# Two-layer transformer on 8 cores: matmuls on the identity in TensorE's waits, matmuls on ones as its first work, and bias rows spread from a tile of full height

## The chip, the cores and the metric

One Trainium2 chip, 8 cores, each running the same program on its own sequence of the batch, without any exchange between cores. The metric is the device time of one execution on the slowest core, in microseconds. Below, TensorE is called PE, VectorE DVE, ScalarE ACT, GpSimd POOL and SyncE SP, as the profile does. TensorE has two clock levels here, 1.2 and 2.4 GHz; the profile gives the granted clock of a stretch as a share of full speed (0.50 or 1.00).

## The reference

Layer 0 has cross attention and a feed-forward part, layer 1 has self attention (causal, rotary), cross attention (rotary) and a feed-forward part. x is 512x256 per core, the context 64x256, 16 heads of 16, feed-forward width 1024, all fp32.

```python
# layer 0
q, k, v = x @ Wq + bq, inp @ Wk + bk, inp @ Wv + bv
x = x + softmax(q k^T / 4) v @ Wo + bo
x = x + gelu(x @ W1 + b1) @ W2 + b2
# layer 1
h = ln1(x);  q, k = rope((h @ sa_wq + sa_bq) / 4), rope(h @ sa_wk + sa_bk)
x = x + softmax(causal(q k^T)) (h @ sa_wv + sa_bv) @ sa_wo + sa_bo
h = ln2(x);  the same with keys and values from the context, no mask
x = x + gelu(ln3(x) @ fc1_w + fc1_b) @ fc2_w + fc2_b
```

## The kernel before

The 512 tokens of a core are two halves of 256 (h = 0, 1), each of two tiles of 128 (i = 0, 1). The work is cut into named steps such as ("heads", l, h, i), the projection of tile i of half h in layer l. A planner (class Plan, lines 457 to 778) knows each step's parts (engine and cost, KINDS), its inputs and the buffers it holds, and lays down, once, in which order every engine takes its steps; each engine then runs its own fixed program in order, and waits on semaphores where an input isn't there yet. So on PE, whatever comes after a waiting step waits too. The order of the loads on SP is written out in LOADS (line 81): wq0, few_rows, ident, x0, ctx, and so on.

Steps that matter below, all on PE: "spread" (line 1045) turns a bias row into a 128-row tile: it multiplies a column of the identity, broadcast to a stationary of 5 rows x 128 columns, with few_rows (5x256). Five such fp32 matmuls are PE's first work; each appears in the trace as two instructions. "heads" of layer 0 comes next and needs turned_lo, the low part of x0, from DVE. "turn", "qflip", "kflip", "shift" and "tokens" are transposes against ident; "cpeak", "cscore", "cweigh" are the cross attention's products; "rows" is the output projection; "up" and "down" are the feed-forward part. Matmuls with high and low parts (fp32r) are written by the helper mm at line 1025. The first instructions of DVE are memsets (lines 1416 to 1422), and its first wait for PE's result is much later.

All matmuls write one of eight PSUM banks; a step waits (readers_before) until the last readers of its bank are through.

Of the kernel before, what the change touches and what calls it, by code (L numbers as in the profile page):

```python
# [21 lines left out]
P = 128  # L22
# [73 lines left out]
COLS = {"b10": 0, "b11": 8}  # L96
N_COLS = 16

POOL_UNITS = {"bank": 8, "probs": 6, "raw": 2, "sine": 1, "split": 2, "key": 1, "hid": 4, "stage": 4,
              "out_t": 1, "heads_out": 1, "feed": 1, "max_row0": 2, "max_row1": 2}  # L100

# [2 lines left out]
KINDS = {  # L104
    "const": [("sp", 0.48), ("lat", 0.65), ("dma", 0.1), ("lat", 0.9)],
    "fetch": [("sp", 0.48), ("lat", 0.65), ("dma", 0.9), ("lat", 0.9)],
    "clear_split": [("pool", 0.95)], "clear_kctx": [("dve", 1.1)], "clear_vals": [("dve", 0.5)],
    "clear_keys": [("pool", 3.5)],
    "spread": [("pe", 0.86), ("dve", 0.6)],
# [35 lines left out]
              "norm2": 0.9, "norm3": 0.9, "behind": 0.9, "ctx_cos": 0.2, "ctx_sin": 0.3, "rope_cos": 0.2,  # L145
              "rope_sin": 0.3}

PE_TIME = {"ckeys": 0.87, "cvals": 0.87, "fold": 0.81, "cweigh": 0.48}

OTHERS = {  # L150
    ("spread", "act"): [("pe", 0.86), ("act", 0.48)],
# [96 lines left out]
    ("up", (2, 1)): 262.5, ("values", (1, 0)): -2374.3, ("values", (1, 1)): -183.2, ("var", (1, 0)): 1638.8,  # L248
    ("var", (1, 1)): -219.4, ("var", (2, 0)): -20.9, ("var", (2, 1)): -250.5, ("var", (3, 0)): -11.9,
    ("var", (3, 1)): 55.0, ("weigh", (1, 0)): -25.9, ("weigh", (1, 1)): -5494.3, ("weighed", (1, 0)): 303.8,  # L250
    ("weighed", (1, 1)): -107.5, ("wload", "co1"): -208.3, ("wload", "cq1"): 707.1, ("wload", "w20"): 211.8,
# [6 lines left out]
}  # L258
NUDGE = {
    ("aggr", 1, 0): 1.1, ("aggr", 1, 1): 3.4, ("aggr", 2, 0): 63.5, ("base", 0, 0): 46.5, ("base", 1, 1): -57.6,  # L260
# [196 lines left out]
class Plan:  # L457
# [7 lines left out]
    def add(self, step, deps=(), follows=None, **holds):  # L465


        self.steps.append(step)
        self.deps[step] = list(deps)
        self.holds[step] = holds  # L470
        self.follows[step] = [follows] if follows else []

    def bank(self, step, *engines, deps=(), follows=None, **holds):
        self.add(step, deps, follows, bank=[(e, step) for e in engines], **holds)

    def lay_down(self):
        add, bank = self.add, self.bank
        for name in CONSTS:
            add(("const", name), [("norm", 1, h, i) for h in range(HALVES) for i in range(TPH)] if name == "norm3" else [])
        for h in range(HALVES):  # L480
            add(("fetch", h))
        add(("clear_split",))
        for l in range(3):
            if l in CROSS_LAYERS:
                add(("clear_kctx", l))
            add(("clear_vals", l))
        for name in SPREADS:
            x = ("spread", name)
            bank(x, last_engine(x), deps=[("const", "few_rows"), ("const", "ident")])
        for l in CROSS_LAYERS:  # L490
            n = l // 2
            bank(("ckeys", l), "dve", deps=[("const", "ctx"), ("const", f"ck{n}"), ("const", "ctx_rows1") if n else ("spread", "ctx0")])
            if l:
                add(("csine", l), [("ckeys", l), ("const", "ctx_cos"), ("const", "ctx_sin")])
                add(("crope", l), [("csine", l)])
                add(("cadd", l), [("crope", l)])
            add(("csplit", l), [("cadd", l) if l else ("ckeys", l), ("clear_split",)], key=[("pe", ("cflip", l))])
            bank(("cflip", l), "act", "dve", deps=[("csplit", l), ("clear_kctx", l), ("const", "ident")])
            bank(("cvals", l), "dve", deps=[("const", "ctx"), ("const", f"cv{n}"), ("const", "ctx_rows1") if n else ("spread", "ctx0"), ("clear_vals", l)])
        for w in WEIGHTS:  # L500
            for j in range(N_PIECES[w]):
                last = [(last_engine(("wsplit", w, j)), ("wsplit", w, j))]
                add(("wload", w, j), stage=last)
                over = {"w11": [("up", 0, h, FC - 1) for h in range(HALVES)],
                        "w21": [("down", 0, h, FC - 1) for h in range(HALVES)],
                        "cq1": [("heads", 1, h, i) for h in range(HALVES) for i in range(TPH)],
                        "co1": [("values", h) for h in range(HALVES)]}.get(w, [])
                add(("wsplit", w, j), [("wload", w, j)] + over)
        early = [("rows", 0, h, i) for h in range(HALVES) for i in range(TPH)] + [("cflip", 2), ("cvals", 2)]
        for p in range(2):  # L510
            add(("clear_keys", p), early)
        for l in range(3):
            for h in range(HALVES):
                self.attention(l, h)
                if l != 1:
                    self.ffn(l, h)
# [279 lines left out]
def build(nc, d):  # L796
    plan = Plan()

    with ExitStack() as ctx:
        def sb(name, shape, dt=F32, c=ctx):  # L800
            return c.enter_context(nc.sbuf_tensor(name, shape, dt))

        def hi_lo(name, shape, c=ctx):
            return [sb(f"{name}_{x}", shape, F32R, c) for x in ("hi", "lo")]
# [6 lines left out]
        W = {}  # L811
        with ExitStack() as c:
            W["wq0"], W["wo0"] = (hi_lo(n, [P, KT, D], c) for n in ("wq0", "wo0"))
            row_q0, few_rows = sb("row_q0", [P, D], c=c), sb("few_rows", [len(FEW_ROWS), D], c=c)
            ctx_t = sb("ctx_t", [P, KT, 2, S], c=c)
            ctx_w = {n: sb(f"ctx_{n}", [P, KT, D], c=c) for n in CTX_W}
            ctx_rows = sb("ctx_rows", [P, len(CTX_ROWS), D], c=c)
            ctx_cos, ctx_sin = sb("ctx_cos", [P, 8], c=c), sb("ctx_sin", [P, 2, 8], c=c)
            key_raw = {l: sb(f"key_raw{l}", [P, D], c=c) for l in CROSS_LAYERS}
            key_sin = sb("key_sin", [P, D], c=c)  # L820
            kctx = {0: sb("kctx0", [P, PAIRS, 2 * S], F32R, c)}
            vctx = {0: sb("vctx0", [P, PAIRS, VW], c=c)}
# [39 lines left out]
        stats, moments, inv_std = (sb(n, [P, NT, w]) for n, w in (("stats", 6), ("moments", 2), ("inv_std", 1)))  # L862
        gelu = [sb(f"gelu{i}", [P, TH]) for i in range(POOL_UNITS["hid"])]
        hid = [hi_lo(f"hid{i}", [P, TH]) for i in range(POOL_UNITS["hid"])]
        banks = [ctx.enter_context(nc.psum_tensor(f"bank{i}", [P, 512], F32)) for i in range(POOL_UNITS["bank"])]


# [11 lines left out]
        def end_of(engine, step):  # L879

            return done[engine, step[0]], plan.position[engine, step]
# [16 lines left out]
        def readers_before(pool, step):  # L898

            return [end_of(e, old) for e, old in plan.previous[pool, step]]  # L900
# [62 lines left out]
        def _(sp):  # L963
            sp = Once(sp)

            for step in plan.program["sp"]:
                kind = step[0]
                if kind == "const":
# [2 lines left out]
                        "ident": lambda: (ident[:], d["ident"]),  # L971
                        "ctx": lambda: (ctx_t[:].rearrange("p a b c -> p (a b c)"), d["ctx"]),
                        "cols": lambda: (cols[:], d["cols"]),
                        "few_rows": lambda: (few_rows[:], d["few_rows"]),
                        "rows_late": lambda: (rows_bc[:, 0:N_LATE_ROWS, :].rearrange("p a b -> p (a b)"),
                                              d["rows"]),
                        "ctx_rows1": lambda: (ctx_rows[:, 2:4, :].rearrange("p a b -> p (a b)"), d["ctx_rows"][:, 2 * D:]),
# [6 lines left out]
                        "rope_cos": lambda: (rope_cos[:].rearrange("p a b -> p (a b)"), d["rope_cos"]),  # L984
                        "rope_sin": lambda: (rope_sin[:].rearrange("p a b c -> p (a b c)"), d["rope_sin"]),
                    }.get(name, lambda: (ctx_w[name][:].rearrange("p k n -> p (k n)"), d[name][0]))()
                    if name == "norm3":
                        for end in latest(*[end_of("dve", ("norm", 1, h, i)) for h in range(HALVES) for i in range(TPH)]):
                            sp.wait_ge(*end)
# [29 lines left out]
        def _(pe):  # L1019
# [22 lines left out]

            for step in plan.program["pe"]:
                kind = step[0]
                if kind == "spread":
                    pe.wait_ge(const_loaded["few_rows"], 16)
                    pe.wait_ge(const_loaded["ident"], 16)
                    for read in readers_before("bank", step):
# [2 lines left out]
                    for n in range(n_rows):  # L1051
                        at = first + n
                        last = mm(bank_of(step)[:, n * D:(n + 1) * D],
                                  ident[0:len(FEW_ROWS), at:at + 1].to_broadcast([len(FEW_ROWS), P]), few_rows[:],
                                  n == 0, n == n_rows - 1)
                elif kind == "ckeys":
                    name = f"ck{step[1] // 2}"
# [338 lines left out]
        def _(dve):  # L1396
# [11 lines left out]
            for step in plan.program["dve"]:  # L1408
                kind = step[0]
                src = bank_of(step) if ("bank", step) in plan.unit else None  # L1410
                if ("act", step) in plan.position:
                    dve.wait_ge(*end_of("act", step))
                if src is not None and ("pe", kind) in done:
                    dve.wait_ge(*end_of("pe", step))
                if kind == "clear_kctx":
                    last = nc.vector.memset(kctx[step[1]][:].bitcast(F32), 0.0)
                elif kind == "clear_vals":

# [460 lines left out]
```

## Time and profile before

| | |
|---|---|
| median of 3 runs | 209.17 us (197.56, 209.17, 210.51) |
| the profiled execution | 197.94 us |
| its span on the slowest core (core 3) | 196.3 us |
| spans of the 8 cores | 189.5 (core 6) to 196.3 us |
| granted TensorE clock, mean of a core | 0.957 (core 3) to 1.000 (core 6) |
| busy, core 3 | PE 173.6, DVE 138.3, ACT 117.0, POOL 74.5 us |

The profiled execution agrees with the shortest of the three runs; two of the three took some 12 us longer, and no profile of them is shown. The span is the time from a core's first to its last instruction; 1.6 us of the 197.94 lie outside it. A matmul's duration in the trace includes the time its last results need to come out, so the rate of a dense stretch is read from the distance of starts.

### The profile page before, as it was taken

The page shows a single profiled execution, that of the slowest core. Times are in us where ns is not written, and L with a number is a line of the kernel's source. Part 1 is how long each engine was busy: PE and PEld are TensorE (multiplying, and loading weights), DVE is VectorE, ACT ScalarE, POOL GpSimd, SP SyncE. Part 2 cuts the span into 40 slices and gives each one's busy share as a digit, 9 for nine tenths or more (in the row PEclk, how much of TensorE's full clock was granted, in tenths as well). Part 3 has the DMA queues.
Part 4 walks back from the last instruction along what each step waited for, and adds up shares of the span by engine and source line. Part 5 has one row for each costly group of instructions (what it writes and reads, how often), then busy time and mean ns, then how long its engine had stood idle before and what let it go on. Part 6 is the DMA issues. An engine that isn't in the chain of part 4 may idle for free.

```text
span 196.3 us, 3968 instructions; the slowest of 8 cores (189.5 to 196.3 us)
## 1 busy us (share of the span) xinstructions
PE 173.6 (88%) x1450; PEld 149.1 (76%) x1450; DVE 138.3 (70%) x383; ACT 117.0 (60%) x248; POOL 74.5 (38%) x96
## 2 busy tenths in 40 slices
PE   0999986989999994998799999998948987999992
PEld 0789854679999993996667777776928754999992
DVE  4358954697178898899799997716994677586321
ACT  3359557865635469668887569794425528715440
POOL 4219840123873104386168212639611002321240
PEclk9999998799999998799699999999985999999999
DMA  5978694784000010303011000000000000000101
GB/s 88 271 200 233 172 187 140 196 231 144 3 0 0 3 53 0 107 7 103 15 53 48 2 2 6 0 3 0 0 5 2 0 3 3 0 2 3 53 0 53
DMA packets 7500, 11.75 MB, mean 60 GB/s; under 512 B 1493, under 2 KB 2874, under 8 KB 7482
## 3 DMA queue, kind: packets, MB, share of 16 engines
q1 hardware_dynamic: 7482, 11.51, 21.8%
q8 instruction: 11, 0.18, 0.4%
q14 instruction: 7, 0.06, 0.1%
HBM read 10.89 MB, written 0.52 MB: 58 GB/s over the span
## 4 chain that ended last, share of the span: by engine, by line
PE 71%; DVE 13%; ACT 4%; DMA 4%; issue 4%; SPq 2%; POOL 1%; DVEq 0%
PE bank L1025 59%; PE bank L1145 6%; DVE bank L1609 4%; PE bank L1103 3%; DMA stage<-in_wq 3%; SPq L793 2%; DVE neg_max L1601 2%; DMA ident<-in_ident 1%; ACT kstack L1354 1%; PE bank L1186 1%; PE bank L1248 1%; DVE neg_max L1609 1%; ACT turned_hi L1325 1%; DVE turned_lo L1503 1%; DVE heads_out L1623 1%
## 5 line engine op out<-in xcount | busy, mean ns | idle before, releaser
L1367 ACT ACTIVATE probs<-bank 128x512 f32<-128x512 f32 x56 | 29.2, 604 | 8.9 <-PE bank L1025 8.7
L1609 DVE CUSTOM_DVE_ANT_0 bank<-bank,behind 128x256 f32<-128x256 f32 (+3 forms) x64 | 29.1, 521 | 0.0
L1391 ACT ACTIVATE gelu<-bank,cols 128x256 f32<-128x256 f32 x32 | 15.1, 475 | 22.1 <-PE bank L1025 22.1
L1788 POOL TENSOR_SCALAR_AFFINE_SELECT probs<-probs 128x256 f32<-128x256 f32 (+1 forms) x24 | 11.9, 504 | 24.1 <-ACT probs L1367 23.6
L1781 POOL TENSOR_TENSOR hid_lo<-gelu,hid_hi 128x256 fp32r<-128x256 f32 x13 | 9.8, 751 | 25.8 <-ACT hid_hi L1391 12.9
L1025 PE MATMUL bank<-turned_hi,up_w_hi 128*128 128x256 f32 x64 | 18.5, 289 | 0.1
L1025 PE MATMUL bank<-down_w_hi,hid_hi 128*128 128x256 f32 x64 | 18.2, 285 | 0.0
L1025 PE MATMUL bank<-turned_hi,up_w_lo 128*128 128x256 f32 x64 | 18.1, 282 | 0.0
L1025 PE MATMUL bank<-turned_lo,up_w_hi 128*128 128x256 f32 x64 | 18.1, 282 | 0.0
L1025 PE MATMUL bank<-down_w_hi,hid_lo 128*128 128x256 f32 x64 | 18.0, 282 | 0.0
L1025 PE MATMUL bank<-down_w_lo,hid_hi 128*128 128x256 f32 x64 | 17.9, 280 | 0.0
L1145 PE MATMUL bank<-ident,split 128*128 128x128 f32 x96 | 14.4, 293 | 2.1 <-DVE key_split L1578 2.0
L1325 ACT ACTIVATE turned_hi<-bank 128x256 fp32r<-128x256 f32 x28 | 10.3, 392 | 8.4 <-PE bank L1103 8.3
L1025 PEld LDWEIGHTS bank<-qstack,kstack 128*128 128x128 f32 x96 | 12.3, 189 | 3.6 <-issue 3.2
L1025 PE MATMUL bank<-qstack,kstack 128*128 128x256 f32 (+1 forms) x96 | 14.5, 291 | 0.6 <-ACT kstack L1354 0.5
L1145 PEld LDWEIGHTS bank<-ident,split 128*128 128x128 f32 x96 | 12.0, 152 | 3.7 <-DVE key_split L1578 2.5
L1503 DVE TENSOR_TENSOR turned_lo<-bank,turned_hi 128x256 fp32r<-128x256 f32 x28 | 11.2, 415 | 4.7 <-ACT turned_hi L1325 4.6
L1025 PE MATMUL bank<-kstack,qstack 128*128 128x256 f32 (+3 forms) x64 | 13.7, 343 | 0.0
L1025 PEld LDWEIGHTS bank<-turned_hi,up_w_hi 128*128 128x128 f32 x64 | 12.2, 190 | 0.4 <-DVE turned_lo L1503 0.3
L1643 DVE TENSOR_TENSOR hid_lo<-gelu,hid_hi 128x256 fp32r<-128x256 f32 x19 | 8.4, 442 | 5.5 <-ACT hid_hi L1391 5.1
L1025 PEld LDWEIGHTS bank<-turned_lo,up_w_hi 128*128 128x128 f32 x64 | 12.2, 191 | 0.0
L1025 PEld LDWEIGHTS bank<-turned_hi,up_w_lo 128*128 128x128 f32 x64 | 12.2, 191 | 0.0
(157 smaller groups left out, 496.1 us busy)
## 6 DMA issues: line engine op xcount, KB each, us to landing
stage<-in_w SPq DMA_DIRECT2D x16, 256.0 KB, 4.3
rows_bc<-in_rows SPq DMA_DIRECT2D x1, 896.0 KB, 7.8
norm_rows<-in_norm SPq DMA_DIRECT2D x3, 256.0 KB, 4.6
stage<-in_wq SPq DMA_DIRECT2D x2, 256.0 KB, 4.3
stage<-in_x SPq DMA_DIRECT2D x2, 256.0 KB, 5.8
ctx_ck<-in_ck SPq DMA_DIRECT2D x2, 256.0 KB, 5.4
stage<-in_wo SPq DMA_DIRECT2D x2, 256.0 KB, 4.7
stream<-in_x SPq DMA_DIRECT2D x2, 256.0 KB, 4.9
```

The costliest lines, as they stand in the source:

```text
L793: return self.engine.dma_start(into, source)
L1025: return nc.tensor.matmul(out, stationary, moving, start=start, stop=stop, **kw)
L1103: last = nc.tensor.transpose(out[:, k * P:(k + 1) * P], src[:, k * P:(k + 1) * P], ident[:])
L1145: last = nc.tensor.transpose(out[:, n * P:(n + 1) * P], src[:, at:at + 2, :, :].rearrange("p h s e -> p (h s e)"), ident[:])
L1325: last = nc.scalar.activation(turned[h][0][:, :, i * P:(i + 1) * P], src[:, 0:D].rearrange("p (k n) -> p k n", k=KT), ACT.Copy)
L1367: last = nc.scalar.activation(probs[u][:], src[:], ACT.Exp, scale=SCALE)
L1391: last = nc.scalar.activation(into[:], src[:, 0:TH], ACT.Gelu_apprx_tanh, bias=col("b11" if l else "b10", c))
L1503: last = nc.vector.tensor_tensor(turned[h][1][:, :, at], src[:, 0:D].rearrange("p (k n) -> p k n", k=KT), turned[h][0][:, :, at].bitcast(F ...
L1609: last = nc.vector.tensor_tensor_reduce(scores, scores, behind[:, T - n_keys:], -1.0, 3e38, ALU.add, ALU.min, neg_max[h][:, i, 4 * g + j:4 ...
L1643: last = nc.vector.tensor_tensor(hid[u][1][:], gelu[u][:], hid[u][0][:].bitcast(F32), ALU.subtract)
L1781: last = nc.gpsimd.tensor_tensor(hid[u][1][:], gelu[u][:], hid[u][0][:].bitcast(F32), ALU.subtract)
L1788: last = nc.gpsimd.affine_select(out=t, in_=t, compare_op=ALU.is_ge, fill=0.0, base=0, pattern=[[0, len(entries)], [1, P]], channel_multip ...
```

## The change

There are three parts. FILL names 17 steps and a number for each, 51 in all; before such a step, PE waits for ident and for the bank, and then issues that many fp32 matmuls of ident with ident (128x128 by 128x128) into the step's own bank, ahead of the step's waits for its data. A new step "warm" is the first on DVE (a memset of a 128x1 tile to one, then a memset of few_rows to zero) and the first on PE (four fp32 matmuls of 128x128 by 128x256, both operands broadcast from that tile, WARM_UPS). And few_rows becomes a tile of 128 rows of which the load fills the first five, so that the spreads multiply 128 rows instead of 5; the load of few_rows waits on SP for the two memsets. The planner's cost of "warm" is 0.001 us, and the orders of all other steps stay as they were.

```diff
+FILL = {
+    ("cpeak", 0, 1, 0, 1): 4, ("cscore", 0, 1, 0): 3, ("cweigh", 2, 1, 0): 2, ("cweigh", 2, 1, 1): 2,
+    ("heads", 0, 0, 0): 6, ("heads", 2, 1, 1): 4, ("qflip", 1, 0, 1, 0): 4, ("qflip", 1, 1, 1, 0): 4,
+    ("rows", 2, 0, 0): 1, ("shift", 1, 0, 2): 1, ("shift", 2, 0, 0): 3, ("shift", 2, 1, 0): 1,
+    ("turn", "a", 0, 0, 0): 1, ("turn", "a", 2, 0, 1): 1, ("turn", "f", 2, 0, 0): 2, ("turn", "x", 1, 1, 0): 7,
+    ("turn", "x", 2, 1, 0): 5,
+}
+    "warm": [("dve", 0.001), ("pe", 0.001)],
+WARM_UPS = 4
...
+        bank(("warm",), "pe")
...
-            row_q0, few_rows = sb("row_q0", [P, D], c=c), sb("few_rows", [len(FEW_ROWS), D], c=c)
+            row_q0, few_rows = sb("row_q0", [P, D], c=c), sb("few_rows", [P, D], c=c)
...
-                        "few_rows": lambda: (few_rows[:], d["few_rows"]),
+                        "few_rows": lambda: (few_rows[0:len(FEW_ROWS), :], d["few_rows"]),
...
+                    if name == "few_rows":
+                        sp.wait_ge(*end_of("dve", ("warm",)))
...
-                if kind == "spread":
+                if step in FILL:
+                    pe.wait_ge(const_loaded["ident"], 16)
+                    for read in readers_before("bank", step):
+                        pe.wait_ge(*read)
+                    for _ in range(FILL[step]):
+                        mm(bank_of(step)[:, 0:P], ident[:], ident[:], True, True)
+                if kind == "warm":
+                    pe.wait_ge(*end_of("dve", step))
+                    for read in readers_before("bank", step):
+                        pe.wait_ge(*read)
+                    for _ in range(WARM_UPS):
+                        last = mm(bank_of(step)[:, 0:D], warm_tile[:].to_broadcast([P, P]), warm_tile[:].to_broadcast([P, D]),
+                                  True, True)
+                elif kind == "spread":
...
-                                  ident[0:len(FEW_ROWS), at:at + 1].to_broadcast([len(FEW_ROWS), P]), few_rows[:],
+                                  ident[:, at:at + 1].to_broadcast([P, P]), few_rows[:],
...
+                if kind == "warm":
+                    nc.vector.memset(warm_tile[:], 1.0)
+                    last = nc.vector.memset(few_rows[:], 0.0)
```

## Rows read from the trace of the kernel before

**Rows 1.** Cores view: span of each core and its mean granted clock

```profile
core 3: 196.3 us, clock 0.957
...
core 6: 189.5 us, clock 1.000
core 7: 195.6 us, clock 0.965
```

**Rows 2.** The page: the granted clock in 40 slices of the span

```profile
PEclk9999998799999998799699999999985999999999
```

**Rows 3.** The page: the chain that ended last, by engine

```profile
PE 71%; DVE 13%; ACT 4%; DMA 4%; issue 4%; SPq 2%; POOL 1%; DVEq 0%
```

**Rows 4.** Timeline, core 3, first 10 us: start, duration, engine, line, operation

```profile
1.25 0.43 SPq L793 DMA_DIRECT2D few_rows<-in_few_rows  x1
...
1.39 0.91 DVE L1416 MEMSET kctx<- 128x1024 f32 x1 [0.16 <-issue]
...
4.48 4.60 PE L1025 MATMUL bank<-few_rows,ident 5*128 5x256 f32 x10 [4.48 <-DMA ident<-in_ident]
...
8.27 0.69 DVE L1468 TENSOR_TENSOR turned_lo<-stage,turned_hi 128x512 fp32r<-128x512 f32 x1 [2.14 <-ACT turned_hi L1304]
...
9.40 0.41 PE L1025 MATMUL bank<-wq_lo,turned_hi 128*128 128x256 f32 x1
...
9.61 0.41 PE L1025 MATMUL bank<-wq_hi,turned_lo 128*128 128x256 f32 x1
```

**Rows 5.** Windows, core 3: stretch, length, busy per engine, PEclk, DMA share, GB/s

```profile
4.00:9.00 5.00, 4.52 (x10) 3.15 (x10) 1.12 (x2) 1.95 (x4) 1.26 (x1) 1.00 0.90 239
9.00:12.70 3.70, 3.70 (x16) 3.50 (x16) 1.83 (x4) 1.67 (x4) 1.28 (x1) 1.00 0.76 206
...
77.50:81.00 3.50, 3.50 (x20) 3.50 (x18) 2.67 (x5) 1.94 (x4) 1.24 (x1) 0.51 0.23 71
...
91.20:94.60 3.40, 1.93 (x14) 1.21 (x12) 3.40 (x24) 3.36 (x8) 0.54 (x1) 1.00 0.48 154
...
145.80:149.20 3.40, 2.03 (x9) 1.50 (x8) 2.04 (x5) 1.01 (x2) 0.74 (x1) 0.50 0.04 10
149.20:152.60 3.40, 3.40 (x18) 3.40 (x17) 1.79 (x5) 2.49 (x5) 0.72 (x1) 0.50 0.00 0
```

**Rows 6.** Windows, core 6: the place that rows 5 show at 91.20:94.60

```profile
87.60:91.00 3.40, 1.91 (x13) 1.21 (x12) 3.40 (x23) 3.36 (x8) 0.54 (x1) 1.00 0.51 154
```

**Rows 7.** Timeline, core 3, PE: five of the waits before FILL steps, and the end

```profile
75.63 0.44 PE L1103 MATMUL bank<-ident,feed 128*128 128x128 f32 x2 [1.71 <-DVE feed L1497]
...
94.96 1.11 PE L1145 MATMUL bank<-ident,split 128*128 128x128 f32 x4 [0.99 <-DVE key_split L1578]
...
143.49 0.44 PE L1103 MATMUL bank<-ident,feed 128*128 128x128 f32 x2 [1.18 <-DVE feed L1497]
...
158.32 0.39 PE L1186 MATMUL bank<-ident,neg_max 128*16 128x128 f32 x2 [0.32 <-DVE neg_max L1601]
...
164.42 0.67 PE L1025 MATMUL bank<-probs,vctx 64*32 64x256 f32 x16 [0.31 <-ACT probs L1367]
...
192.51 0.28 PE L1025 MATMUL bank<-down_w_hi,hid_lo 128*128 128x256 f32 x1
```

**Rows 8.** Timeline, core 6, PE: the same places, and the last two matmuls

```profile
73.07 0.44 PE L1103 MATMUL bank<-ident,feed 128*128 128x128 f32 x2 [1.71 <-DVE feed L1497]
...
138.81 0.44 PE L1103 MATMUL bank<-ident,feed 128*128 128x128 f32 x2 [1.18 <-DVE feed L1497]
...
151.47 0.39 PE L1186 MATMUL bank<-ident,neg_max 128*16 128x128 f32 x2 [0.32 <-DVE neg_max L1601]
...
185.55 0.28 PE L1025 MATMUL bank<-down_w_lo,hid_hi 128*128 128x256 f32 x1
185.66 0.28 PE L1025 MATMUL bank<-down_w_hi,hid_lo 128*128 128x256 f32 x1
```

**Rows 9.** Chain in order of time, core 3: its one long DMA piece

```profile
25.02 5.52 DMA stage<-in_wq
```

More of the change, by code:

```diff
@@ L146 @@
               "rope_sin": 0.3}
-PE_TIME = {"ckeys": 0.87, "cvals": 0.87, "fold": 0.81, "cweigh": 0.48}
+WARM_UPS = 4
+PE_TIME = {"warm": 0.001, "ckeys": 0.87, "cvals": 0.87, "fold": 0.81, "cweigh": 0.48}
 OTHERS = {
@@ L249 @@
     ("var", (1, 1)): -219.4, ("var", (2, 0)): -20.9, ("var", (2, 1)): -250.5, ("var", (3, 0)): -11.9,
-    ("var", (3, 1)): 55.0, ("weigh", (1, 0)): -25.9, ("weigh", (1, 1)): -5494.3, ("weighed", (1, 0)): 303.8,
-    ("weighed", (1, 1)): -107.5, ("wload", "co1"): -208.3, ("wload", "cq1"): 707.1, ("wload", "w20"): 211.8,
[6 rows of a table removed]
+    ("var", (3, 1)): 55.0, ("warm", ()): 3000.0, ("weigh", (1, 0)): -25.9, ("weigh", (1, 1)): -5494.3,
+    ("weighed", (1, 0)): 303.8, ("weighed", (1, 1)): -107.5, ("wload", "co1"): -208.3, ("wload", "cq1"): 707.1,
[6 rows of a table added]
 }
@@ L864, in build @@
         hid = [hi_lo(f"hid{i}", [P, TH]) for i in range(POOL_UNITS["hid"])]
+        warm_tile = sb("warm_tile", [P, 1])
         banks = [ctx.enter_context(nc.psum_tensor(f"bank{i}", [P, 512], F32)) for i in range(POOL_UNITS["bank"])]
@@ L1412, in _ @@
                     dve.wait_ge(*end_of("act", step))
-                if src is not None and ("pe", kind) in done:
+                if src is not None and ("pe", kind) in done and kind != "warm":
                     dve.wait_ge(*end_of("pe", step))
-                if kind == "clear_kctx":
+                if kind == "warm":
+                    nc.vector.memset(warm_tile[:], 1.0)
+                    last = nc.vector.memset(few_rows[:], 0.0)
+                elif kind == "clear_kctx":
                     last = nc.vector.memset(kctx[step[1]][:].bitcast(F32), 0.0)
```

12 rows, old and new, of the table LEAN are left out of this document.

## The prediction

> **What bounds the kernel now.** I read the view of all cores first. The eight cores do the same work, yet core 6 needs 189.5 us and core 3 196.3 us [rows 1], and what goes with the span is the mean granted clock: 1.000 against 0.957. With a clock of 0.50 in its low stretches, a core's time there is 2 x (1 - mean) x span: 16.9 us on core 3, 13.7 us on core 7, none on core 6. The page's line of the clock shows where: four dips on core 3, near 35, 80, 95 and 145 to 150 us [rows 2]. The chain that ended last runs over PE for 71% of the span [rows 3], so PE's speed is worth its time almost everywhere.
>
> Next the windows. The dip at 77.5 us lasts about 3.5 us, and so does every other but the last, which lasts twice as long: at 145.8 the engine is busy for 2.03 of 3.40 us at 0.50 and stays there, then for all of 3.40 at 0.50, and only then is back [rows 5]. 13.7 us on core 7 are four such stretches (one, one, two), 16.9 on core 3 are five. Ahead of a dip PE is half idle: 1.93 of 3.40 us busy at 91.2 [rows 5]. That isn't enough to tell who drops: core 6 is busy for 1.91 of 3.40 us at the same place and keeps 1.00 [rows 6]. So the waits there are near to what brings a dip about, and small differences in time part the cores.
>
> Then the timelines of cores 3 and 6, for what a dip costs. The same instruction stands at 75.63 and 73.07 (core 3 is 2.56 late), at 143.49 and 138.81 (4.68 late), at 158.32 and 151.47 (6.85 late); the last matmuls at 192.51 and 185.66 (6.85) [rows 7, 8]. The two dips in the middle cost 4.68 - 2.56 = 2.12 us, so 1.06 each, and the double one 6.85 - 4.68 = 2.17 us.
>
> Last the start. The column of the clock shows 1.00 from the beginning, but that is only because no clock record is older: starts of 256-column matmuls are 0.21 us apart at 9.40 [rows 4] and 0.11 at the end [rows 8], so the array is at 1.2 GHz there. PE had by then been busy with the spreads for 4.52 of 5.00 us [rows 5], which did not lift the clock; they use 5 of the 128 rows. On core 3 it rises at about 12.7, after 3.7 us of full-height matmuls.
>
> **What the change does to the start.** Two memsets go ahead of DVE's others. One of 1024 columns takes 0.91 us [rows 4], so 256 columns take about 0.25, the small one less; DVE had been free from 0.87, and so SP's load of few_rows, which now waits, leaves at about 1.3 instead of 1.25 [rows 4]. Behind it on SP stand all loads, ident and x0 first: 0.1 us later at most, taken as 0.1. DVE's own memsets behind are 0.3 us late and nobody waits for them before PE's first result.
>
> PE starts at about 1.3 with 8 instructions of fp32 with 256 columns. The ten spreads of this size took 4.60 us, 0.46 each at the low clock [rows 4], so they take at most 3.7 us and end by 5.0. The spreads could start at 4.48, so they lose up to 0.5. From 77.5 on, 3.50 us of full-height work at the low clock brought it back [rows 5]; if it comes as soon here, that is at about 5, and I take 4.5 and 7.5 as the ends. The spreads, 4.6 us at the low clock and 2.3 at the high one, then end between 7.3 and 8.6. Behind them are six matmuls with ident, 12 instructions of 128 columns: half of 0.46 for the columns and half again for the clock is 0.115 each, 1.4 us together. So the layer-0 heads can start between 8.7 and 10.0, where they started at 9.02; they also wait for turned_lo, which is there at 8.27 + 0.69 = 8.96 [rows 4] and now 0.1 later. The start of the heads therefore stays where it is, at about 9.1. What is won is the stretch from there to 12.7, where PE was busy without a gap for 3.70 us at half speed [rows 5]: 1.85 us at most. The cover is thin here: should the clock come late, the six matmuls stand on the path.
>
> Whether this reaches the end is a question to the loads: the chain has one DMA piece, 5.52 us from 25.02 [rows 9]. Its load is issued on SP behind the row of maxima, which PE's work sets, so it moves forward with PE, but 206 to 239 GB/s are moving by then [rows 5] and it may not land as much earlier. Bounds 0 and 1.85; I take 1.5: the 1.85 less the 0.1 of the later loads and 0.25 for the DMA, since the larger part of the chain is PE's.
>
> **What the fills cost.** 45 matmuls are left, 90 instructions of 0.115 us, 0.23 a matmul: 10.4 us more of PE. They stand in waits that PE has anyway: 7 (1.61 us) in 1.71, 4 (0.92) in 0.99, 5 (1.15) in 1.18, 1 (0.23) in 0.32, and 2 (0.46) in 0.31 [rows 7]. The last is 0.15 over, but a wait is counted from when the last result is out, 0.28 us after a start, while the next matmul may start after 0.11 [rows 8]; those 0.17 us make it fit. The twelve other sites I take as fitting as well; 0.15 at each is 1.8 us, the bound above. Below there is no gain but by the clock. Only the step itself is behind them on PE, and its data come from DVE or ACT at a time that the fills don't touch. The banks they write are free by then: the step would have had to wait for the same readers.
>
> **What they give.** With the waits filled, PE is busy for some 3.1 of 3.4 us where it was for 1.93 (1.93 + 5 x 0.23). No dip, so core 3 gets back 2.12 + 2.17 = 4.3 us, and of its first dip, near 35 us, about another 1.06 (7 matmuls stand ahead of it, 1.6 us). All of the idle stretches before the four dips have a fill.
>
> **Sum.** Core 3: 197.94 - 1.5 - 1.06 - 4.3 = 191.1. Core 7, which hadn't the first dip, has 195.6 - 1.5 - 4.3 = 189.8 of span, and with the 1.6 us outside it 191.4. The slowest core counts: 191.4 us, 6.5 less than the profiled 197.94, or 3.3%. The median of the three runs shown, 209.17, is 11.2 us above that execution; if a median after the change falls on such a run, it is 191.4 + 11.6 (209.17 - 197.56) = 203.0, without the change having done it.
>
> **Rivals.**
> - *One core still dips.* There are eight cores, and the one that keeps the double dip sets the time: 191.4 + 2.2 = 193.6. For it: cores 3 and 6 part with the same busy time [rows 5, 6]. Against it: both get 1.2 us more of it. 0.17.
> - *The gain of the start is lost in the loads.* 191.4 + 1.5 = 192.9. 0.13.
> - *Only the start gains.* A product of the identity with itself is nearly all zeros and may not hold the clock: 197.94 - 1.5 = 196.4. Nothing in the trace shows such a product; the transposes multiply data. 0.10.
> - *Made-up work neither lifts nor holds the clock: slower.* Then PE runs 3.7 us of ones, 4.6 of spreads and 2.8 of ident (twice 1.4) at the low clock from 1.3, and the heads start at 12.4 instead of 9.02: 3.4 us. Three later fills of 4 (1.84 at the low clock) stand in or at low stretches, over their waits by some 0.7 each. 197.94 + 3.4 + 2.1 = 203.4. It decides if the heads' matmuls are still 0.21 apart and start after 10.5. Against it: full-height work did lift the clock from 77.5 on [rows 5]. 0.05.
> - *More work on PE pulls a whole die down.* The clocks here are 0.50 or 1.00 in every stretch I read, and no die stands out [rows 1]. The only price in the runs is the 11.6 us between the shortest and the median: 203.0. It decides if the cores of one die show a lower clock than the other's over long stretches. 0.03. The Trainium skill (TensorE: Matmul & The Clock Gate, Part 1) has such a rule: with three or more cores of a die in dense matmuls, a limit on the current takes the die to 13/16 of the clock, and operands of all zeros or ones don't set it off. By that rule the ones and the near-zero identity would not bring it about, though a clock that stays up might; this profile shows no stretch at 0.81.
>
> **How the numbers follow.** The forecast has 0.52. From like to like, a change under 2% (4 us), about what a measurement can tell, is "same": only-the-start, and shares of the others where a dip stays on several cores, 0.2 in all; over 2% faster is 0.72; slower 0.08, the last two rivals. The forecast's own range is 189.0 (start worth 1.85 and half a core's spread better) to 193.5 (start nothing, fills 0.6 over). The range of all reaches from 188.5 to 203.5: the upper end takes in the rivals up to the slow ones, and the case that the median is one of the long runs, to which I give 2 in 10.
>
> **What would show it.** Right: the page's clock line at 9 throughout; starts of the first heads matmuls 0.11 apart, at about 9.1; no idle before turn, qflip and shift at the fill sites, and their steps at the same distance from each other as on core 6 (65.7 us from the first to the second row of rows 8); spans of all cores between 187 and 190. Wrong: clock digits below 9 behind the fill sites; a heads start past 10; ident matmuls more than 0.12 apart, which would push the steps; the DMA piece behind 25 us grown by what PE gained.

## The result, and the profile after

| | before | after |
|---|---|---|
| runs, us | 197.56, 209.17, 210.51, 198.23 | 191.73, 191.25, 192.10, 191.20 |
| median, us | 203.7 | 191.49 |
| profiled execution, us | 197.94 | 191.73 |
| its span on the slowest core, us | 196.3 (core 3) | 190.1 (core 1) |
| spans of the 8 cores, us | 189.5 to 196.3 | 187.2 to 190.1 |

The change makes the kernel faster: 0.968 [0.963, 0.973] of the time before, or 3.2% less. That is less than the two medians suggest, since the ratio leaves out the two long runs of before. 191.4 us was forecast.

First the page of after, its lines of PE, of the granted clock and of the chain, and the group of the instructions that the fills added:

```profile
PE   7999998799999999998899999998999999999992
...
PEclk9999999999999999999999999999999999999999
...
PE 60%; DMA 13%; DVE 11%; issue 5%; ACT 4%; POOL 4%; SPq 1%; POOLq 0%; DVEq 0%
...
L1038 PE MATMUL bank<-ident 128*128 128x128 f32 x102 | 14.5, 278 | 0.0
```

The clock's four dips of [rows 2] are gone. 102 instructions are the 51 fills. PE's share of the chain has fallen from 71% [rows 3] to 60%, and DMA's has grown from 4% to 13%: a larger part of the time now hangs on loads.

The view of all cores of after:

```profile
core 1: 190.1 us, clock 1.000
...
core 3: 189.4 us, clock 1.000
...
core 7: 188.9 us, clock 0.996
```

Core 3 and core 7 of [rows 1] had 0.957 and 0.965. The cores now lie within 2.9 us of each other, where they lay within 6.8.

Windows of after, core 3, the stretch that answers to 91.20:94.60 of [rows 5]; then its timeline, with the start and one pair of fill sites:

```profile
87.90:91.30 3.40, 2.82 (x22) 2.48 (x22) 3.40 (x22) 3.36 (x8) 0.38 (x1) 1.00 0.50 154
```

```profile
0.86 0.06 DVE L1442 MEMSET warm_tile<- 128x1 f32 x1 [0.86 <-PEq L1900]
0.95 0.27 DVE L1443 MEMSET few_rows<- 128x256 f32 x1
...
1.25 0.43 SPq L803 DMA_DIRECT2D few_rows<-in_few_rows  x1
1.27 3.78 PE L1038 MATMUL bank<-warm_tile 128*128 128x256 f32 x8 [1.27 <-DVE few_rows L1443]
...
4.85 2.49 PE L1038 MATMUL bank<-few_rows,ident 128*128 128x256 f32 x10
7.17 1.50 PE L1038 MATMUL bank<-ident 128*128 128x128 f32 x12
...
7.83 0.69 DVE L1497 TENSOR_TENSOR turned_lo<-stage,turned_hi 128x512 fp32r<-128x512 f32 x1 [1.75 <-ACT turned_hi L1330]
...
8.57 0.39 PE L1038 MATMUL bank<-wq_hi,turned_hi 128*128 128x256 f32 x1
...
8.80 0.28 PE L1038 MATMUL bank<-wq_lo,turned_hi 128*128 128x256 f32 x1
...
8.91 0.28 PE L1038 MATMUL bank<-wq_hi,turned_lo 128*128 128x256 f32 x1
...
71.35 1.73 PE L1038 MATMUL bank<-ident 128*128 128x128 f32 x14
73.22 0.44 PE L1129 MATMUL bank<-ident,feed 128*128 128x128 f32 x2
...
138.96 0.44 PE L1129 MATMUL bank<-ident,feed 128*128 128x128 f32 x2
...
185.59 0.28 PE L1038 MATMUL bank<-down_w_hi,hid_lo 128*128 128x256 f32 x1
```

The window shows PE busy for 2.82 us where it was for 1.93 (some 3.1 were forecast), and the clock at 1.00. In the timeline the ten spreads take 2.49 us instead of 4.60 [rows 4], and the first heads matmuls start 0.11 apart instead of 0.21. At 71.35 seven fills fill a wait that [rows 7] show as 1.71 us of idle time, and the step behind them carries no wait any more. From it to the next of its kind is 138.96 - 73.22 = 65.74 us, the same as on core 6 before, which had no dip (138.81 - 73.07 in [rows 8]).

Where the 6.9 us of core 3 went can be read off two marks on PE, the start of the first matmul of "up" in layer 0 and that of the last matmul. Means over the cores of the profiled execution, in us, from their timelines:

| | before | after |
|---|---|---|
| the granted clock rises to 1.00 | 13.4 (12.0 to 15.6) | 5.4 (4.5 to 7.0) |
| first heads matmul | 9.11 | 8.62 |
| first "shift" | 21.46 | 19.35 |
| first "up" | 40.48 | 38.96 |
| from first "shift" to first "up" | 19.0 | 19.6 |
| from there to the last matmul | 150.3 on five cores, 149.2 and 148.6 on cores 2 and 4, 146.0 on core 6 | 145.8 on all eight |

The start is ahead by 2.1 us at first "shift" and by 1.5 at first "up". Cores 2 and 4 of before lack one of the middle dips. On core 3 first "up" went from 42.22 to 39.79 (2.4) and the rest from 150.3 to 145.8 (4.5).

### The profile page after: what moved, and what is told of

Its sections match the earlier page's. It is cut to its first block, busy times and chain, and to the rows that moved or that the text cites. A ratio compares the mean times of both kernels' runs of the same rounds, so it can differ in the third digit from the quotient of the medians.

```text
span 190.1 us, 4185 instructions; the slowest of 8 cores (187.2 to 190.1 us)
## 1 busy us (share of the span) xinstructions
PE 179.7 (95%) x1560; PEld 156.1 (82%) x1560; DVE 138.0 (73%) x385; ACT 116.6 (61%) x248; POOL 74.8 (39%) x96
## 4 chain that ended last, share of the span: by engine, by line
PE 60%; DMA 13%; DVE 11%; issue 5%; ACT 4%; POOL 4%; SPq 1%; POOLq 0%; DVEq 0%
PE bank L1038 52%; DMA stage<-in_wq 4%; DVE bank L1638 4%; DMA stage<-in_w 3%; PE bank L1171 3%; DMA stage<-in_wo 3%; DMA ctx_sin<-in_ctx_sin 2%; PE bank L1129 2%; DVE neg_max L1630 2%; POOL wo_lo L1733 1%; ACT kstack L1380 1%; PE bank L1212 1%; DMA qstack<-max_row 1%; DVE neg_max L1638 1%; PE bank L1274 1%
## 5 line engine op out<-in xcount | busy, mean ns | idle before, releaser
L1038 PE MATMUL bank<-turned_hi,up_w_hi 128*128 128x256 f32 x64 | 18.5, 289 | 0.2 <-DVE turned_lo L1532 0.2
L1038 PE MATMUL bank<-turned_hi,up_w_lo 128*128 128x256 f32 x64 | 18.1, 283 | 0.0
L1038 PE MATMUL bank<-turned_lo,up_w_hi 128*128 128x256 f32 x64 | 18.1, 282 | 0.0
L1038 PE MATMUL bank<-ident 128*128 128x128 f32 x102 | 14.5, 278 | 0.0
L1038 PEld LDWEIGHTS bank<-ident 128*128 128x128 f32 x102 | 12.8, 191 | 1.3 <-issue 1.2
L1171 PE MATMUL bank<-ident,split 128*128 128x128 f32 x96 | 13.3, 277 | 0.3
L1171 PEld LDWEIGHTS bank<-ident,split 128*128 128x128 f32 x96 | 10.7, 141 | 2.1 <-DVE split L1604 0.9
```

What stands on the lines that cost most here:

```text
L1038: return nc.tensor.matmul(out, stationary, moving, start=start, stop=stop, **kw)
L1171: last = nc.tensor.transpose(out[:, n * P:(n + 1) * P], src[:, at:at + 2, :, :].rearrange("p h s e -> p (h s e)"), ident[:])
```

## The experiments

They ran on three chips, each beside the kernel before: on the first (before: 197.59 us) the parts of the change, on the second (197.12) the fills of five rows, of zeros, the earlier load and the change once more, on the third (198.12) the doubled fills, the five rows without the six fills and the earlier load without the change. "Rest" is the time from first "up" to the last matmul; marks are means over the cores of the profiled execution.

**The fills without the start** (the fills before the layer-0 heads left out too)

```diff
 # the kernel before, plus
+FILL = { ... the change's table without ("heads", 0, 0, 0): 6 ... }
+                if step in FILL:
+                    ... the change's waits and ident matmuls ...
```

> The kernel before with the fills alone (45 of the 51 matmuls; the six ahead of the first heads belong to the start and are left out). Theory: the two parts add. The fills hold the clock: rows of the clock at 9 from 39 us on, the distance from the first 'up' matmul of layer 0 to the end is 149.6 us on every core as after the change (it was 154.1 on core 3 and 149.8 on core 6 before), the start stays at the low clock until 12 to 15 us, and the time is 191.5 + 1.5 = 193.0 us. Rival (a quick start alone moves the waits, the fills do nothing): dips near 80, 95 and 145 stay and the time is 197.9 us.

Measured: 194.15 us, 0.985 [0.977, 0.994]. The rest is 145.81 on the four cores of die 0 (the expectation counts it to the end of the span, 3.8 us later), and the mean of first "up" is 40.28, where before had 40.48. So the fills bring the whole 4.5 us of the rest and cost nothing ahead of it; from first "shift" to first "up" it is 18.57, since the early dip of cores 3 and 4 is gone too. The total is over a microsecond above what was expected, and the cores and one window of core 4 (columns as in [rows 5]) show why:

```profile
die 0 (median of its cores): 189.9 us, clock 0.999
die 1 (median of its cores): 191.9 us, clock 0.982
```

```profile
47.20:54.20 7.00, 7.00 (x55) 7.00 (x54) 1.52 (x4) 3.79 (x10) 6.25 (x4) 0.81 0.00 0
```

Die 1 ran for 16.7 to 19.9 us at a granted clock of 0.81, in three stretches: one in each feed-forward part and one at the change from layer 0 to layer 1. Its rest is 147.2 to 147.6.

**The start without the fills**

```diff
-FILL = { ... }
+FILL = {("heads", 0, 0, 0): 6}
```

> The change without 45 of its 51 fills: ones first, spreads of full height, the six matmuls ahead of the first heads. Theory: the clock is up by 5 to 7 us, the first 'up' matmul comes 1.5 us earlier than before, the dips near 80, 95 and 145 stay on most cores and cost 4.3 us: 191.5 + 4.3 = 195.8 us to 196.4 us. Rival (the start does it all): no dips, 191.5 us.

Measured: 195.47 us, 0.990 [0.984, 0.995]. First "up" is at 38.74 in the mean, as with the whole change, and the rest is 146.7 to 150.9: the dips are back on all eight cores. The marks add: the fills give the rest its 4.5 us, the start gives first "up" its 1.5. The totals agree with that within their intervals: 0.985 x 0.990 = 0.975, and the change has 0.968 and 0.972 in its two comparisons. The same window on this kernel's core 4:

```profile
45.30:52.10 6.80, 6.80 (x53) 6.80 (x53) 1.51 (x4) 3.79 (x10) 6.05 (x4) 0.81 0.00 0
```

So 0.81 occurs on this chip without any fill behind the start; the fills aren't its cause. The kernel before probably has it there too, though no trace of it on this chip was kept: over its seven runs the mean clock goes down to 0.937 on die 1 and not below 0.956 on die 0.

**The start without the ones**

```diff
-                    for _ in range(WARM_UPS):
-                        last = mm(bank_of(step)[:, 0:D], warm_tile[:].to_broadcast([P, P]), warm_tile[:].to_broadcast([P, D]),
-                                  True, True)
+                    last = mm(bank_of(step)[:, 0:1], warm_tile[:].to_broadcast([P, P]), warm_tile[:], True, True)
```

> The change with one matmul of one column in place of the four on ones (and everything else kept). Theory (PE's early work lifts the clock, so taking 3.4 us of it away makes it late): the clock rises about 3.5 us after the spreads start, at 8 to 9 us; spreads at the low clock until then, and the six matmuls behind them put the first heads at about 10.2 instead of 8.6; 1.0 to 1.5 us more than the change: 192.5 to 193.0 us. Rival (the height of the spreads alone is enough, since the heads wait for their data anyway): 191.5 us.

Measured: 194.26 us, 0.985 [0.978, 0.991], with 0.81 on die 1 again (rest 146.9 to 147.4 there, 145.8 on die 0). Timeline of its core 3:

```profile
4.45 4.60 PE L1038 MATMUL bank<-few_rows,ident 128*128 128x256 f32 x10 [2.59 <-DMA ident<-in_ident]
8.84 1.86 PE L1038 MATMUL bank<-ident 128*128 128x128 f32 x12
10.46 0.36 PE L1038 MATMUL bank<-wq_hi,turned_hi 128*128 128x256 f32 x1
```

On this core the full-height spreads now run at the low clock throughout (4.60 us). The clock rises at 9.4 in the mean and first "up" is at 40.41, against 38.96 with the change and 38.74 in the run of the start alone: the ones are worth 1.5 us, the whole gain of the start. The total is above the 193.0 expected, as for the fills alone, by the stretches at 0.81.

**The spreads of five rows again, the ones kept**

```diff
-                                  ident[:, at:at + 1].to_broadcast([P, P]), few_rows[:],
+                                  ident[0:len(FEW_ROWS), at:at + 1].to_broadcast([len(FEW_ROWS), P]),
+                                  few_rows[0:len(FEW_ROWS), :],
```

> The change with the spreads multiplying 5 rows again, ones and fills kept. Theory (the ones lift the clock, what follows needs only to keep it): the clock is up at about 5 as after the change; the spreads take 2.3 us, the six matmuls follow, and the time is 191.5 us. Rival (5-row matmuls don't count as work): a dip of some 3.5 us begins near 8 us and the heads start at the low clock; 1.0 to 1.5 us more, 192.5 to 193.0 us.

Measured: 195.42 us, 0.989 [0.983, 0.996]. My theory fell, and the rival's price was too low. Timeline of its core 3:

```profile
1.27 3.78 PE L1038 MATMUL bank<-warm_tile 128*128 128x256 f32 x8 [1.27 <-DVE few_rows L1444]
...
5.08 4.60 PE L1038 MATMUL bank<-few_rows,ident 5*128 5x256 f32 x10
9.61 2.93 PE L1038 MATMUL bank<-ident 128*128 128x128 f32 x12
12.19 0.56 PE L1038 MATMUL bank<-wq_hi,turned_hi 128*128 128x256 f32 x1
```

In this execution the same ones lifted the clock on no core before 12.7. The spreads took 4.60 us, the six fills 2.93 issued at the low clock and on the path, and the heads started at 12.13 in the mean. First "up" is at 43.21, 4.2 us later than with the change and 2.7 later than before. That is the slower rival's start (heads at 12.4), set off by five rows instead of by made-up data.

**As the last, without the six fills**

```diff
-    ... ("heads", 0, 0, 0): 6, ...
```

> The run e4 (spreads of 5 rows, ones kept) without the six matmuls ahead of the first heads. Theory (in e4 they ran at the low clock on the path, 2.6 us, and the rest of its loss is the heads at the low clock): first heads at 9.6 instead of 12.2, the clock still up at 12.7 to 14, and 2.5 us less at the first 'up' matmul: 193 us, as the fills alone. Rival (in e4 the loads are late too): above 194.5 us.

Measured: 193.42 us, 0.980 [0.973, 0.987]. The total is near what was expected, the way there isn't. Here the ones did lift the clock, at 4.2 to 5.1, on six cores, and it fell again behind the spreads of five rows. Windows of its core 0:

```profile
5.00:8.40 3.40, 3.19 (x17) 2.54 (x17) 1.72 (x3) 1.75 (x3) 0.95 (x2) 1.00 1.04 265
8.40:11.80 3.40, 3.40 (x14) 2.93 (x13) 1.33 (x4) 1.84 (x3) 0.96 (x1) 0.51 0.96 264
```

The first stretch has 2.4 us of five-row spreads and behind them the first heads matmuls, of full height. The heads start at 8.44 in the mean and first "up" is at 39.60, earlier than the 40.7 that was expected (2.5 less than 43.21).

Up to the spreads, this kernel and the one before it do the same, so whether the ones alone lift the clock isn't settled by the kernel. It isn't settled by the chip either: in two more executions of the kernel with the six fills (194.22 and 194.72 us), cores 0, 2 and 3 of the one and core 0 of the other have a mean clock of 0.988 to 0.991 and spans of 188.7 to 190.7, where their neighbours without a dip have 192.4 to 192.9. The start before a core's first clock record counts as 1.00 in this mean, so a late rise doesn't show in it; one dip and a span some 3 us shorter is what an early rise lost again leaves (core 0 of the kernel without the six fills has 0.991). So it differs between executions and cores. What holds in both is that the five-row spreads neither lifted the clock nor kept it, where spreads of full height behind the same ones kept it on every core. Full-height spreads and ones without the six fills were not run.

**Fills of five rows instead of 128**

```diff
-                        mm(bank_of(step)[:, 0:P], ident[:], ident[:], True, True)
+                        mm(bank_of(step)[:, 0:P], ident[0:5, :], ident[0:5, :], True, True)
```

> The change with every fill multiplying 5 rows of ident (5x128 by 5x128) instead of 128: the same instructions at the same places and of the same length. Theory (as with the spreads, 5-row matmuls do not count): the dips near 80, 95 and 145 are back on most cores, which costs 4.3 us, and the six ahead of the heads change nothing: 195.8 us. Rival (that an instruction is issued is what counts): 191.5 us.

Measured: 197.96 us, 1.003 [0.998, 1.008]. The rest is 147.2 to 152.8. The page's clock, and two windows of core 7 with the seven fills of the first:

```profile
PEclk9999979999999996699999999999955999999999
```

```profile
72.00:75.40 3.40, 3.40 (x29) 2.92 (x26) 2.70 (x9) 3.30 (x7) 0.94 (x2) 1.00 0.00 0
75.40:78.80 3.40, 3.40 (x18) 3.18 (x17) 3.35 (x7) 1.94 (x4) 1.27 (x1) 0.50 0.02 5
```

```profile
72.93 1.82 PE L1038 MATMUL bank<-ident 5*128 5x128 f32 x14
```

The view shows PE busy for all of 3.40 us, and in the next stretch the clock is 0.50. Some 2.1 us of the 3.40 are five-row fills, where the kernel before waited; the remainder is full-height work. As many instructions of the same length stand in the same waits; only the rows are fewer. The total is 2 us above the expected one for two reasons: four cores have five stretches at 0.50 behind first "up", where no core of before has more than four, and fills issued at the low clock no longer fit (core 3, with the four of before, has a rest of 151.3 against 150.3).

**Fills of zeros, full height**

```diff
-                        mm(bank_of(step)[:, 0:P], ident[:], ident[:], True, True)
+                        mm(bank_of(step)[:, 0:P], zero_tile[:].to_broadcast([P, P]), zero_tile[:].to_broadcast([P, P]), True, True)
...
+                    nc.vector.memset(zero_tile[:], 0.0)
```

> The change with every fill multiplying zeros by zeros at full height (128x128, broadcast from one column of zeros) instead of ident by ident. Theory (height and issue count, the values do not): no dips, 191.5 us. Rival (values count): dips as without the fills, 195.8 us.

Measured: 191.51 us, 0.973 [0.967, 0.978], rest 145.78 on all cores. Zeros hold the clock as well as the identity does, and the rival that a product of near zeros wouldn't hold it has fallen.

**38 fills more: all twice, but for those before layer 0's heads, cpeak and cscore**

```diff
-                    for _ in range(FILL[step]):
+                    for _ in range(FILL[step] * (1 if step[1] == 0 else 2)):
```

> The change with every fill after layer 0's scores doubled (38 more matmuls of ident, 76 instructions; the six ahead of the heads and the seven in layer 0's cross attention stay). Theory (the fills are as long as the waits, and not more): each added matmul costs its 0.22 us but for what the waits have left: 38 x 0.22 = 8.4 us, less some 1.0 us of room, so 191.8 + 7.4 = 199 us, slower than before the change. Rival (PE has more room than the profile shows): 193 us or less.

Measured: 196.47 us, 0.996 [0.992, 1.000]. No dips, first "up" at 39.39, the rest 150.1, 4.3 us more. The 37 further fills behind first "up" are 8.4 us of PE (0.227 each), so 4.1 us of them were hidden: on average 0.3 at each of the 13 sites. Timeline of its core 0:

```profile
71.83 3.29 PE L1038 MATMUL bank<-ident 128*128 128x128 f32 x28
74.95 0.38 PE L1129 MATMUL bank<-ident,feed 128*128 128x128 f32 x2
75.17 1.95 PE L1038 MATMUL bank<-ident 128*128 128x128 f32 x16
```

The step starts 3.12 us after the first of 28 instructions, where it starts 1.87 after the first of 14 with the change: of the 1.6 us that were added, 1.25 hold it back and the remainder was hidden. So a fill costs in full once the room is used up. My expectation of 199 missed because it allowed 1.0 us of room in all, and the change's numbers leave 4.1, 0.3 a site. One of the ten runs took 215.64 us; it is taken up with the rivals below.

**The load of ctx_sin ahead of the one that waits.** After the change, the chain of waits of core 1, the slowest, has this stretch (start, duration, what), and the timeline beside it:

```profile
23.68 5.55 DMA stage<-in_wq
...
29.91 0.70 DVE wq_lo L1497
...
30.64 0.33 SPq L803
...
31.01 4.48 DMA ctx_sin<-in_ctx_sin
...
35.65 0.76 POOL key_sin L1690
...
36.77 0.43 DVE turned_lo L1532
```

```profile
35.65 0.28 PE L1038 MATMUL bank<-wo_hi,turned_lo 128*128 128x256 f32 x1
35.65 0.74 POOL L1690 TENSOR_TENSOR key_sin<-key_raw,ctx_sin 128x256 f32<-128x256 f32 x1 [9.99 <-DMA ctx_sin<-in_ctx_sin]
...
37.25 0.39 PE L1038 MATMUL bank<-wo_hi,turned_hi 128*128 128x256 f32 x1 [1.32 <-DVE turned_lo L1532]
```

ctx_sin needs no buffer that anyone holds, but it stands on SP behind the load of the output weights of layer 1's cross attention, which waits for its stage buffer until wq_lo is through. POOL waits 9.99 us for it, DVE has key_raw behind POOL, and PE's rows step has turned_lo behind DVE: 1.32 us of idle time. The same load on core 1 of before:

```profile
32.24 0.43 SPq L793 DMA_DIRECT2D ctx_sin<-in_ctx_sin  x1
...
35.23 0.75 POOL L1661 TENSOR_TENSOR key_sin<-key_raw,ctx_sin 128x256 f32<-128x256 f32 x1 [8.06 <-DMA ctx_sin<-in_ctx_sin]
```

It was issued 1.23 us later there and was there 0.4 us sooner. In the mean over the cores it is issued at 32.3 before and 30.0 after, and lands at 34.9 and 34.0: the load itself takes 3.95 us instead of 2.56, so that 1.4 of the 2.3 us are lost. What slows it isn't shown. The experiment issues it earlier, behind the load of layer 1's query weights; on top of the change and, as a control, on top of the kernel before.

```diff
         self.position, self.uses = {}, {}
+        sp = self.program["sp"]
+        sp.remove(("const", "ctx_sin"))
+        sp.insert(sp.index(("wload", "wq1", 0)) + 1, ("const", "ctx_sin"))
```

> The change with the load of ctx_sin (8 KB) issued on SP right behind that of wq1, where SP waits anyway, instead of behind co1's, seven us later; all other orders kept. Theory (after the change the start is held by loads: POOL's key_sin waits for ctx_sin, DVE's key_raw for it, and turned_lo and PE's rows matmuls stand behind it on their engines): PE's wait of 1.0 to 2.0 us before the second 'rows' of layer 0 goes, the first 'up' matmul comes 1.0 us earlier, and the time is 190.5 us, ratio to the change 0.995. Rival (another load ends that wait at the same time): no change in time.

> The kernel before with ctx_sin's load behind wq1's on SP, as in e8, and nothing else. Theory (the load of ctx_sin ends a wait of PE only where PE's start is fast): no change that can be measured, ratio 0.998 to 1.002, save for a core like core 3 of the profile before, which waited for it. Rival (the early load is worth its 1.1 us in any case): ratio 0.994.

Measured on the change: 190.65 us, 0.966 [0.962, 0.971], with one of six runs at 206.50 us (taken up below); the change itself, on the same chip:

> The change itself again, beside the three variants below and on the chip that they run on. 191.5 us; where the cores of one die show a clock of 0.81 in the feed-forward part, as in the runs of e1 to e4, 2 us more on that die.

It took 191.82 us, 0.972 [0.968, 0.976]. The two intervals overlap, so the totals alone don't tell the two kernels apart, but the traces do: first "shift" is at 19.50 and 19.44, and from there to first "up" it is 18.8 us (standard error over the cores 0.14) against 19.5 (0.23; 19.6 in the other execution of the change), 0.7 less. Measured on the kernel before: 198.24 us, 1.000 [0.992, 1.007], 19.2 (0.39) against 19.0 (0.34) from mark to mark, and 18.6 (0.21) against 18.5 (0.10) without the two cores of each that have an early dip: nothing gained. The total alone would not rule out the rival's 0.994.

Which part of the change makes the wait isn't settled. PE waits for this turned_lo by 0.3 us or more on no core of before, on none with the fills alone and on one (0.44) with the start alone, but on all eight with the start without the ones (0.33 to 1.09) and on seven of eight in both executions of the change (0.47 to 1.37). With the earlier load no core has it. Core 1 of the version on the change:

```profile
24.47 0.43 SPq L806 DMA_DIRECT2D ctx_sin<-in_ctx_sin  x1
...
28.88 0.74 POOL L1693 TENSOR_TENSOR key_sin<-key_raw,ctx_sin 128x256 f32<-128x256 f32 x1 [2.33 <-DMA ctx_sin<-in_ctx_sin]
...
35.25 0.28 PE L1041 MATMUL bank<-wo_hi,turned_lo 128*128 128x256 f32 x1
35.38 0.39 PE L1041 MATMUL bank<-wo_hi,turned_hi 128*128 128x256 f32 x1
```

PE goes on without a gap. This is the fastest version here, 6.5 us below the kernel before on the same chip.

## Why the prediction was right, and where it wasn't

The total, 191.4, is within 0.1 us of the median and 0.3 of the profiled execution. That it is so near is partly luck, as its steps stand differently.

- **The dips: right.** 4.3 us was forecast for the two middle dips and the double one; five cores got back 4.5 and now have 145.8 like everyone. The fills alone bring it, zeros do it too, and fills of five rows don't: it is full-height work in the waits that holds the clock.
- **The fills cost nothing: right.** The rest is 145.8 against 146.0 on the dip-free core 6 of before, and twice the fills shows 0.3 us of room a site on average. The rule by which they were found to fit (the wait, plus 0.17, less the fills) gives 0.0 to 0.3 at the five sites of [rows 7].
- **The loads' 0.1 us: wrong.** The memset of few_rows, 0.27 us, ends at 1.22, and its load leaves at 1.25 as before [rows 4].
- **The ones, the clock, the spreads and the six fills: right in the mean.** The ones start at 1.27 and take 3.78 (1.3 and 3.7 forecast), the clock is up between 4.5 and 7.0 (bounds 4.5 and 7.5), six fills take 8.57 - 7.17 = 1.40. But the ones alone don't always do it, as the two kernels with five-row spreads show; with spreads of full height behind them the rise came by 7.5 on every core of every kernel that had both.
- **The heads at about 9.1: wrong in what holds them.** They start at 8.57 on core 3 and 8.62 in the mean (8.86 when the change ran again). The prediction tied them to turned_lo at 9.06. The step does wait for it, but on core 3 it was there at 8.52, since ACT had its half of x0 at 7.16 instead of 7.61 though the load was issued at the same time, and on core 1 at 6.97, where the heads start at 9.36. What they follow is the end of the six fills: 7.17 + 1.40 = 8.57 on core 3.
- **1.5 us of the start kept: the right size by a half-right route.** First "up" is 1.5 earlier in the mean. It isn't 1.85 less small losses, though: 2.1 us had been won by first "shift" (0.5 of it the earlier heads), and 0.6 was lost again by first "up" (1.0 against the fills alone, whose 18.57 has no dip in it; the earlier load returns 0.7 of that). The place was right, and so was the worry that a load issued earlier may not land as much earlier; but the long piece wasn't slowed (5.55 against 5.52 in [rows 9]). What is late is ctx_sin, a load queued on SP behind another that waits: 3.95 us from issue to landing instead of 2.56, where the sum had 0.25 for all of DMA. On core 1 it took all of it: first "shift" 21.79 before and 19.84 after, first "up" 40.14 and 40.47. So the rival "lost in the loads" holds on the core that now sets the time.
- **The sum's core: wrong.** Core 7 was to be the slowest at 189.8 and has 188.9. The slowest is core 1, at 190.1, for want of the start's gain.
- **The rivals.** "One core still dips" didn't come about: the rest is 145.8 on all eight. "Only the start gains" fell with the fills alone and the fills of zeros. The slower rival has the right mechanism for another cause, five rows. "A whole die pulled down" did come about, but not through the change. On one chip die 1 had stretches at 0.81 that cost its cores some 1.1 to 1.8 us, without the fills too. And on the other two chips one run each, of which no trace was kept, was far longer: 206.50 us with the earlier load (mean clocks of die 1: 0.932, 0.928, 0.824, 0.824) and 215.64 us with the doubled fills (0.821, 0.823, 0.919, 0.920), die 0 at 1.00 both times. That is the rival's sign, and more than its price of 203.0. None of the ten runs of the change had it, while two of the four of before took 209.17 and 210.51 us, their clocks not kept. The Trainium skill (TensorE: Matmul & The Clock Gate, Part 1) says that three cores of a die in dense matmuls bring the die to 13/16 of the clock and that it stays so under the load. 0.81 is that level. The traces, with eight busy cores in each, have it only in stretches of 4 to 8 us on one chip; means of 0.82 fit a core at that level nearly throughout.

## What to carry to other kernels

Where one core of a kernel keeps the full clock and the others dip, the difference between them over the same stretch (here 150.3 and 146.0 us) is what steady work on PE is worth there, and PE's waits can hold that work at no cost as long as each filling is shorter than its wait. Fillings of 128 rows held the clock and fillings of five rows didn't, though the profile called PE busy with both; heights between weren't run. After such a change look next at the loads that stand on a queue behind one that waits for a buffer: here one of them came to end on the path.

## What was not expected of the hardware

- PE busy for 3.40 of 3.40 us, 2.1 of them on five-row fills in its waits, and the clock at 0.50 in the stretch behind; the same fills at 128 rows, of zeros too, keep 1.00.
- The same 3.78 us of ones at the start lifted the clock at 4.2 to 5.1 us on six cores in one profiled execution and on none in another, with five-row spreads behind them in both.
- A small load (ctx_sin) took 3.95 us from issue to landing where it had taken 2.56, though issued 2.3 us earlier; why is open.
- One die of one chip at a granted clock of 0.81 for 13.6 to 19.9 us of the span, in all four kernels traced there. What sets it off is open; with and without fills it takes about the same time (16.7 and 18.1 us on core 4). No trace of the other two chips shows it, but one untraced run on each has mean clocks down to 0.82 on die 1.
